# Relation stage of a graph network: merge sums and additions in units of four tiles instead of eight

## What was changed

In every iteration from the fifth on, TensorE sums the four tiles of unit i-4 into bank 7 and VectorE adds them in the same iteration. The 0/1 matrices are still made by eight tiles, at the end of each odd iteration. TensorE now waits for the message of unit i-4 alone (before: both units of the eight tiles), and for the additions of the unit before, since both use the same columns of bank 7. The numbers of matmuls, additions and window loads are unchanged.

```diff
@@ relation_edges, VectorE
+            def main_hots(u):
+                j0, n = m.tiles[u]
+                wait(dve, summed, 2 * (u - 1))
+                v.tensor_tensor(m.hot_main[u % 2][:, 0:n, :], spread(order.main[:, j0:j0 + n], P),
+                                along(c["lane"][:, :], n), ALU.is_equal).then_inc(m.main_hot, 1)
+
+            def add_sums(k):
+                t0, n = units[k]
+                _, at = nc.values_load_multi_w_load_instructions(
+                    order.at[W][0:1, k // 2, k % 2 * FOUR:k % 2 * FOUR + n], engines=[v.engine], min_val=0,
+                    max_val=(NW - 1) * W, skip_runtime_bounds_check_because="windows are below NW by their making")
+                dve.wait_ge(summed, k + 1)
+                for i in range(n):
+                    done = (four_added, k + 1) if i == n - 1 else (one_added, (FOUR - 1) * k + i + 1)
+                    m.add(dve, acc[:, bass.ds(at[i], W)], ps[:, 7, i * W:(i + 1) * W], *done)
...
-                if i >= 4 and (i - 4) // 2 < NU:
-                    m.part_adds(dve, (i - 4) // 2, i % 2)
+                if i >= 4:
+                    add_sums(i - 4)
...
                 if i >= 3 and i % 2 == 1 and (i - 3) // 2 < NU:
-                    m.main_hots(nc.vector, (i - 3) // 2)
-            for u in range((K + 1 - 4) // 2 + 1, NU):
-                m.part_adds(dve, u, 0)
-                m.part_adds(dve, u, 1)
-            dve.wait_ge(m.main_added, NU)
+                    main_hots((i - 3) // 2)
+            for k in range(K - 2, K):
+                add_sums(k)
+            dve.wait_ge(four_added, K)
@@ relation_edges, TensorE
+            def sums(k):
+                t0, n = units[k]
+                pe.wait_ge(m.main_hot, k // 2 + 1)
+                pe.wait_ge(written, k + 1)
+                wait(pe, four_added, k)
+                for i in range(n):
+                    last = t.matmul(ps[:, 7, i * W:(i + 1) * W], m.hot_main[k // 2 % 2][:, k % 2 * FOUR + i, :],
+                                    msgs[:, (t0 + i) * W:(t0 + i + 1) * W], start=True, stop=True)
+                last.then_inc(summed, 1)
...
-                if i >= 4 and i % 2 == 0:
-                    u = (i - 4) // 2
-                    pe.wait_ge(written, min(2 * u + 2, K))
-                    m.main_sums(pe, u)
+                if i >= 4:
+                    sums(i - 4)
...
-            for u in range((K + 1 - 4) // 2 + 1, NU):
-                pe.wait_ge(written, min(2 * u + 2, K))
-                m.main_sums(pe, u)
+            for k in range(K - 2, K):
+                sums(k)
```

More of the change, by code:

```diff
@@ L1120, in main_adds @@
                      PSUM_OF[self.nc][:, self.banks[u % 2], i * W:(i + 1) * W], *done)
[L1122 to L1134, removed]
     def rest_adds(self, dve, u):
@@ L1250, in relation_edges @@
             s.sem(n) for n in ("h_high", "h_rested", "h_mid", "h_parted", "h_turned", "hT_ready"))
-        multiplied, chosen, messaged, written = (s.sem(n) for n in ("multiplied", "chosen", "messaged", "written"))
+        multiplied, chosen, written, summed, four_added, one_added = (
+            s.sem(n) for n in ("multiplied", "chosen", "written", "summed", "four_added", "one_added"))
         block = ctx.enter_context(nc.Block())
```

## The program it belongs to

```python
def _L2_gnn_ref(inputs, norm, weight1, weight2, bias1, bias2, src, dst, rel_type):
    h1 = jax.nn.relu(jnp.einsum('ni,rij->nrj', inputs, weight1) + bias1)
    h2 = jnp.einsum('nrj,rjo->nro', h1, weight2)
    msg = h2[src, rel_type] * norm
    agg = jax.ops.segment_sum(msg, dst, num_segments=inputs.shape[0])
    return jax.nn.relu(agg + bias2)
```

## Baseline

| what | value |
|---|---|
| median of 3 runs | 5062.05 us (5057.61 to 5063.8) |
| the profiled execution's own time | 5068.27 us |
| its span in the trace | 5066.6 us |
| PE busy | 3042.3 us (60%) |
| DVE (VectorE) busy | 3326.4 us (66%) |
| ACT (ScalarE) busy | 1033.4 us (20%) |
| POOL (GpSimd) busy | 2584.6 us (51%) |
| granted TensorE clock, mean | 0.65 |
| second choices of the relation stage | 3172.6 to 3985.4 us |

### Its profile

The page is one execution under the profiler, slowest core; times in us unless marked ns, Lnnn a source line. Parts: engine busy times, 40 slices in busy tenths (PEclk is TensorE's granted clock), DMA queues, the critical chain, the costliest instruction groups (busy, mean ns, idle before and its releaser), DMA issues. The chain is left out here.

```text
span 5066.6 us, 60291 instructions
## 1 busy us (share of the span) xinstructions
PE 3042.3 (60%) x18147; PEld 2537.6 (50%) x18147; DVE 3326.4 (66%) x8916; ACT 1033.4 (20%) x2347; POOL 2584.6 (51%) x2405
## 2 busy tenths in 40 slices
PE   3786814542366645445555442888888763666667
PEld 2564602221266644445555441666666563666667
DVE  4878725775444437767777996777777687344478
ACT  2332301110000002100002554444444110000003
POOL 0278777777777742377771002777500002777700
PEclk9999956676555555555555555888878655555566
DMA  1111101114211152212221221111100132111123
GB/s 40 36 31 28 38 2 34 40 41 138 68 19 19 19 27 83 75 34 39 40 39 31 51 50 39 20 20 20 16 1 1 35 112 87 19 19 19 19 92 141
DMA packets 287198, 212.91 MB, mean 42 GB/s; under 512 B 211002, under 2 KB 255964, under 8 KB 286892
## 3 DMA queue, kind: packets, MB, share of 16 engines
q1 hardware_dynamic: 143052, 90.50, 7.5%
q0 software_dynamic: 75072, 50.40, 6.4%
q10 hardware_dynamic: 68768, 68.25, 4.1%
HBM read 129.43 MB, written 79.43 MB: 41 GB/s over the span
## 5 line engine op out<-in xcount | busy, mean ns | idle before, releaser
L1074 POOL DMA_INDIRECT last_rows<-tmp_table,keep_take x391 | 427.8, 1094 | 749.9 <-SPq L1180 631.0
L1074 POOL DMA_INDIRECT l_rows<-tmp_table,keep_take x391 | 399.9, 1023 | 565.3 <-POOLq L172 446.4
L530 POOL DMA_INDIRECT tmp_sorted<-sort_pay,sort_row x391 | 440.1, 1126 | 293.4 <-DVE sort_row L631 174.4
L1074 POOL DMA_INDIRECT l_rows<-tmp_table,l_take x391 | 429.8, 1099 | 149.7 <-issue 118.9
L1074 POOL DMA_INDIRECT gcn_rows<-tmp_table,keep_take x391 | 428.1, 1095 | 134.0 <-issue 118.9
L542 POOL DMA_INDIRECT tmp_sorted<-sort_cnt,sort_row x391 | 394.2, 1008 | 119.2 <-issue 119.2
L1095 DVE TENSOR_TENSOR l_acc<-l_acc,psum 128x49 f32 (+2 forms) x1222 | 267.2, 219 | 241.5 <-PE psum L1152 92.9
L687 DVE SCALAR_TENSOR_TENSOR sort_run<-psum,sort_early 128x392 f32<-128x392 f32 x391 | 196.8, 557 | 232.0 <-PE psum L822 232.0
L822 PE MATMUL psum<-sort_zw,sort_pohT 128*128 128x392 bf16 x391 | 125.5, 466 | 316.7 <-ACT sort_pohT L898 316.3
L1152 PE MATMUL psum<-last_rows,last_hot_main 128*128 128x48 f32 x782 | 176.9, 413 | 226.7 <-ACTq L1086 147.6
L1798 PE MATMUL psum<-l_rows,n_hot 128*128 x784 | 173.7, 414 | 203.3 <-DVE n_hot L1809 203.3
(11 more groups left out here) (351 smaller groups left out, 8854.5 us busy)
## 6 DMA issues: line engine op xcount, KB each, us to landing
flt_gate<-tmp_sorted SPq DMA_DIRECT2D x48, 208.0 KB
tmp_table<-n_row ACTq DMA_DIRECT2D x14, 700.0 KB, 3.3
n_x<-tmp_table SPq DMA_DIRECT2D x28, 350.0 KB, 3.3
tmp_table<-sort_hot ACTq DMA_DIRECT2D x14, 686.0 KB, 4.4
sort_hot<-in_x ACTq DMA_DIRECT2D x14, 672.0 KB, 6.7
n_x<-in_x SPq DMA_DIRECT2D x14, 672.0 KB, 4.7
tmp_table<-l_acc ACTq DMA_DIRECT2D x28, 336.0 KB, 5.1
n_x<-tmp_table SPq DMA_DIRECT2D x28, 336.0 KB, 3.0
```

The source lines that it names most:

```text
L530: nc.gpsimd.indirect_dma_start(out=d["sorted"], in_=pay[:, t, :], in_offset=None, out_offset=bass.IndirectOffsetOnAxis(ap=row[0][:, t:t + ...
L1074: self.nc.gpsimd.indirect_dma_start(out=self.msgs[:, j * self.S:(j + 1) * self.S], out_offset=None, in_=table, in_offset=bass.IndirectOffs ...
```

## Forecast, written ahead of the run

Neither VectorE nor TensorE was taken as always busy in the relation stage; they wait in turns. From 5062 us, 90 us for the shorter leading sums and about 10 us for the clock gave 4962 us, range 4905 to 5005.

## On the chip

Run time went down by 2.6%.

The kernel after took 4930.74 us, median of 4 runs (4923.49 to 4932.19), against 5062.32 us before (5057.61 to 5063.8): 131.6 us less, ratio 0.9739, 95% interval 0.9722 to 0.9756.

The account below looks back on a forecast made before the run.

Parts of the forecast that it names:

- the eight sums stand ahead of both of VectorE's waits: Relation stage: VectorE waits for eight tiles' sums, 44.0 us in 400, then for the second product, 37.0 us more.
- Four sums are moved into the odd iteration: Relation stage: the other four tiles' sums go where VectorE works without a break and TensorE has slack, 2.2 us idle; hidden.
- Shorter leading sums: Wait before the first additions: halving the sums ahead removes nearly all of 1.85 us; 1.83 us a pair, 90 us.
- The clock may add to it: Second product's wait, 75 us: shorter TensorE idle time may keep the clock up and shrink it; about 10 us counted.
- the other term, 90 us: Wait before the first additions, 1.83 us a pair over 49 pairs, taken as nearly all saved.
- the case of 4910 us: Second product's wait: most of its 75 us goes because the clock stays up; near 4910 us, chance 0.35.
- The other side: Odd iteration: the moved sums delay both products, VectorE waits 2.2 us more a pair; 5080 us, slower given 0.03.
- The two waits come about 17.0 us apart: Relation stage: VectorE and TensorE take turns waiting, once in every two iterations, 24 waits in 400 us.

## Review

### Why the prediction was right in direction and short in size

**The cause of the outcome.** The kernel gained 131.6 us (5062.32 to 4930.74) because two waits of VectorE on TensorE, for the sums and for the second product, shrank from 1.79 + 1.54 us (53.8 and 46.2 us in 30 pairs of iterations) to 0 + 0.61 us (21.3 in 35) a pair, 2.72 us less, and 49 x 2.72 = 133 us. TensorE's lower clock is what had made them long, and it spends less time there: the mean granted clock of the stage rose from 0.80 to 0.92, and the clock fell in 18 of 35 pairs where it had fallen in all. Shown by taking the clock alone: with ten unread matmuls placed in TensorE's idle stretch of the kernel before, still eight tiles to a unit, the clock was 1.00 and the time 4931.63 us against 5068.58, 137 us less. With the clock held at 1.00 in the kernel after as well it took 4902.47 us, so that at an even clock the smaller unit is worth only 29 us.

The gains do not add up, and this table is the shortest way to see how they hang together. "Ahead" is how many tiles' sums stand ahead of the second product in an even iteration, "odd" how many are done in an odd one; each gain is against runs of before on the same chip.

| ahead | odd | unread matmuls in the idle stretch | mean clock | idle before the sums, us a pair | gain, us |
|---|---|---|---|---|---|
| 8 | 0 | 0 | 0.80 | 2.19 | 0 (before) |
| 8 | 4 (unread) | 0 | 0.92 | 1.44 | 90.2 |
| 8 (four done twice) | 4 | 0 | 0.93 | 1.41 | 95.3 |
| 8 (the last four after the signal) | 4 | 0 | 0.93 | 1.41 | 101.8 |
| 4 | 1 | 0 | 0.85 | 1.85 | 95.9 |
| 4 | 4 | 0 | 0.92 | 1.55 | 131.6 (the change) |
| 8 | 0 | 10 | 1.00 | filled | 137.0 |
| 4 | 4 | 6 | 1.00 | 0.55 left | 166.1 |

**What the prediction said, point by point.**

- *VectorE and TensorE wait for each other, once in two iterations, and the eight sums stand ahead of both of VectorE's waits.* Right. It also held that shortening them helps because the second product comes earlier with them. That was put to the test: when four extra matmuls were set behind the four sums, after their signal, VectorE never waited before its additions, but 44.2 us in 500 before its second choice, and the kernel took 4966.79 us, against 4973.25 with the extra ones ahead of the signal. Of the 25 us that the wait before the additions made up there (0.51 us a pair), at most 6.5 us came, within the spread of the runs: by itself it is worth little or nothing.
- *Four sums are moved into the odd iteration and are hidden there in TensorE's slack, at no cost.* True, but this was thought neutral, and it was not: the moved work is a gain. The kernel before, with four extra, unread matmuls in each odd iteration, was 90.2 us faster. The step left out is what the slack did: TensorE idled for 2.2 us and its clock fell in it, so the eight fp32 sums ran at 0.50 in 3.62 us; at 1.00 they take 1.96 us. The idle stretch ends when VectorE's comparison ends; a busier odd iteration brings TensorE to it later, and with 1.44 us left of it the clock fell in 12 of 33 pairs and not in all.
- *Shorter leading sums are worth 1.83 us a pair, 90 us.* As a size for that half of the change this held: with four leading sums and only one in the odd iterations (three tiles in eight left out) the gain was 95.9 us. Part of that is the clock's too, 0.85 and not 0.80. At the full clock the shorter sums are worth only 29 us. The working halved 3.62 us to about 1.8 us for four tiles, as if the clock stayed at 0.50 in them; in the kernel after they took 1.09 us in 26 of 35 pairs, and 1.22 us in the mean. The wait for the sums would have gone either way: it is gone too where the clock fell in 32 of 33 pairs (4962.77 us).
- *The clock may add to it, counted as 10 us, with a chance of 0.35 that most of 75 us comes and the time is near 4910 us.* This is the term that was mis-sized. The wait for the second product fell by 0.93 us a pair, 46 us, not 10. This error of 36 us covers the 31 us between 4962 and 4931; the other term, 90 us, was 2 us too large (1.79 x 49 = 88). What came lies between the forecast and the case of 4910 us. The reasoning behind it treated the clock as up or down for good; the trace after shows it alternating, with two exceptions in 35 pairs. After 1.85 us idle it fell for 2.9 us; that slow stretch made TensorE late, the next idle time was 1.05 us, and the clock held through that pair, in which TensorE caught up. So the clock still costs something after the change: filling the idle stretch of the kernel after took its gain from 131.6 to 166.1 us, each beside its own runs of before.
- *The other side, work in the odd iteration delays both products there, 5080 us.* It did not come. At the full clock four sums take 0.99 us in the odd iteration, and even with them TensorE idled 1.55 us a pair.
- *The two waits come about 17.0 us apart, read from 24 waits in 400 us.* By that count it is 16.7 us; the figure entered no term.

The Trainium skill (TensorE: Matmul & The Clock Gate, section on the HAM clock gate) says that "the default state is throttled, and activity releases the throttle". By that rule more work on TensorE can make a kernel faster, and the runs agree, with 90.2 and 137.0 us from work that nobody reads. The same page's section on oscillation tells of a matmul kernel that waits for DMA between its tiles and whose clock falls and rises again with every tile; this case's trace agrees in that the clock fell to 0.50 and rose to 1.00 within each pair of iterations before, here with TensorE waiting for VectorE.

**What stays open.** A part of the gain of the shorter sums at the natural clock is length and a part is clock, and no run had four tiles ahead at exactly the clock of before; only at 1.00 is the length alone known (29 us). The alternation was read from the trace (18 falls in 35 pairs), not set up on purpose. When the clock falls stays open as well: behind 1.55 us of idle time it fell in some pairs and held in others of the same run (the kernel before with four extra matmuls in each odd iteration). And the idle stretch was only filled, never removed: no run made the comparison, on whose end the sums wait, earlier.

### What to carry to other kernels

Where TensorE has a short idle stretch in every period and low-work matmuls behind it, look at the granted clock stretch by stretch before costing a change: the price of what follows can be double (3.62 against 1.96 us for the same eight sums), and moving work out of the busy iteration into the slack one can pay twice. Cost such a change with the durations at both levels, and expect terms not to add up. A cheap test of how much is the clock's is to put unread matmuls into the idle stretch.

### What the runs showed of the hardware

- Work without any use made the kernel faster: four fp32 sums in each odd iteration by 90.2 us (ratio 0.9818), ten bf16 matmuls in the idle stretch by 137.0 us (0.9728).
- An idle time of 2.2 us on TensorE, with 48-column fp32 matmuls behind it, was enough for the clock to be at 0.50 in every pair before; in the kernel after, in the two pairs shown, the clock fell behind 1.85 us of idle time and held through 1.05 us. With four extra matmuls in each odd iteration of the kernel before, 1.55 us of idle time stood both before sums of 3.36 us, at the lower clock, and before the same sums in 1.96 us.
- Periods with a fall of the clock and periods without can alternate: in the kernel after the clock fell in 18 of 35 pairs of iterations, in every second one with two exceptions.
- Eight tiles' fp32 sums took 3.62 us at 0.50 and 1.96 us at 1.00; VectorE's second choice took 950 ns in the median before and after alike.
